# Normalising ahead of the attention pass: order of activations and roots on ScalarE, four pairs of banks for the products, row scaling on GpSimd

### Which function is being tuned?

```python
# second layer, its last part (z: node rows after a 128x64 product; statistics over all nodes)
z = (z - mu) * rsqrt(var + EPS) * gamma + beta
x = _layernorm(x + z * sigmoid(z), axis=-1)     # per node, over 64 features
# third layer, its first part
h = x @ weight + h_bias                         # then m = h[src] * attention, summed by dst
```

### Which lines change?

ScalarE first activates all 14 blocks in place, and only then takes the squares and roots of the blocks in turn. The products of block b go to one of four pairs of banks (b modulo 4) and start when that block is activated and the pair was given free by block b - 4. The scaling of the residual rows moves from VectorE (step 9 of 11) to GpSimd (the last step of 9, after the bias). The loops of this stage's turns are written out on ScalarE, VectorE and GpSimd. Activation and product have semaphores of their own.

```diff
-        d_norm = Turns("d_norm", 11, of=d_l1)
+        d_norm = Turns("d_norm", 9, of=d_l1)
+        s_silu, s_rows = sem("z_activated"), sem("z_rows_and_product")
...
-            with eng.Fori(1, DITERS) as i:
-                run(i, even + odd + late)
+            if written_out:
+                for i in range(1, DITERS):
+                    run(i, even + odd + late)
+            else:
+                with eng.Fori(1, DITERS) as i:
+                    run(i, even + odd + late)
...
+        def rows_at(b):
+            u = b % 4
+            return banks[:, 2 * u:2 * u + 2, :].rearrange("p b n -> p (b n)")[:, 0:BN]
+
+        def rows_and_products_of(u):
+            return rows_at(u).rearrange("p (t a f) -> p t a f", a=2, f=H)
...
+            if early:
+
+                def row_scale(b, h):
+                    return pool.tensor_tensor(tiles(resid, b), nod[:, h, 1, :, :], over_features(ln[:, h, 1, :]), ALU.mult)
+
+                turns(pool, d_norm, [(9, row_scale)], written_out=True)
             pool.wait_ge(s_table, tables + 1)
...
-                    turns(act, d_norm, [(1, silu_in_place), (5, ln_square), (7, ln_std)])
+                    for b in range(NB):
+                        silu_in_place(b, b % 2).then_inc(s_silu, 1)
+                    turns(act, d_norm, [(3, ln_square), (5, ln_std)], written_out=True)
...
-                    last = T.matmul(nb(h, t // 4)[:, (t % 4) * P:(t % 4 + 1) * P], feat[:, b * BN + t * P:b * BN + (t + 1) * P],
+                    last = T.matmul(rows_at(b)[:, t * P:(t + 1) * P], feat[:, b * BN + t * P:b * BN + (t + 1) * P],
                                     w_norm[:, :, :].rearrange("p a f -> p (a f)"), start=True, stop=True)
...
-                        d_norm.wait(pe, b // 2, b % 2, 2)
-                        done(rows_and_product(b, b % 2), d_norm, b % 2)
+                        pe.wait_ge(s_silu, b + 1)
+                        if b >= 4:
+                            pe.wait_ge(d_norm.turn[b % 2], (b // 2 - 2) * d_norm.steps + 8)
+                        rows_and_product(b, b % 2).then_inc(s_rows, 1)
...
                 def row_sum(b, h):
-                    return V.tensor_reduce(ln[:, h, 0, :], hi_lo(h, 0)[:, :, 0, :], AX.X, ALU.add)
+                    dve.wait_ge(s_rows, b + 1)
+                    return V.tensor_reduce(ln[:, h, 0, :], rows_and_products_of(b)[:, :, 0, :], AX.X, ALU.add)
...
-                    turns(dve, d_norm, [(3, row_sum), (4, row_center), (6, ln_var), (8, ln_rstd), (9, row_scale),
-                                        (10, product_scale), (11, product_bias)])
+                    turns(dve, d_norm, [(1, row_sum), (2, row_center), (4, ln_var), (6, ln_rstd), (7, product_scale),
+                                        (8, product_bias)], written_out=True)
+                    for h in range(2):
+                        dve.wait_ge(d_norm.turn[h], DITERS * d_norm.steps + 1)
```

More of the change, by code:

```diff
@@ L481, in halves, with turns @@
             return [t[lo:hi, h, j * HB:(j + 1) * HB] for j in range(2)]
-        def turns(eng, d, steps, place=lambda step: step, period=None):
+        def turns(eng, d, steps, place=lambda step: step, period=None, written_out=False):
             period = period or d.steps
@@ L1975, in row_sum @@
                 def row_sum(b, h):
-                    return V.tensor_reduce(ln[:, h, 0, :], hi_lo(h, 0)[:, :, 0, :], AX.X, ALU.add)
+                    dve.wait_ge(s_rows, b + 1)
+                    return V.tensor_reduce(ln[:, h, 0, :], rows_and_products_of(b)[:, :, 0, :], AX.X, ALU.add)
                 def row_center(b, h):
                     return V.scalar_tensor_tensor(nod[:, h, 1, :, :], over_features(ln[:, h, 0, :]), -1.0 / H,
-                                                  hi_lo(h, 0)[:, :, 0, :], ALU.mult, ALU.add)
-                def row_scale(b, h):
-                    return V.tensor_tensor(tiles(resid, b), nod[:, h, 1, :, :], over_features(ln[:, h, 1, :]), ALU.mult)
+                                                  rows_and_products_of(b)[:, :, 0, :], ALU.mult, ALU.add)
                 def product_scale(b, h):
                     stored(dve, d_l1, b, h)
-                    return V.tensor_tensor(nod[:, h, 0, :, :], hi_lo(h, 0)[:, :, 1, :], over_features(ln[:, h, 1, :]),
-                                           ALU.mult)
+                    return V.tensor_tensor(nod[:, h, 0, :, :], rows_and_products_of(b)[:, :, 1, :],
+                                           over_features(ln[:, h, 1, :]), ALU.mult)
                 def product_bias(b, h):
```

### What does the profiler show before the change?

The page is one execution under the profiler, slowest core; times in us unless marked ns, Lnnn a source line. Parts: engine busy times, 40 slices in busy tenths (PEclk is TensorE's granted clock), DMA queues, the critical chain, the costliest instruction groups (busy, mean ns, idle before and its releaser), DMA issues.

```text
span 9014.9 us, 163525 instructions
## 1 busy us (share of the span) xinstructions
PE 5434.1 (60%) x62971; PEld 4715.0 (52%) x62971; DVE 2921.7 (32%) x5181; ACT 1301.5 (14%) x1613; POOL 3562.5 (40%) x3543
## 2 busy tenths in 40 slices
PE   6999889933333333333652455544555455799999
PEld 6999779922222222222542344433444344799998
DVE  6999521111111111112863323332332332311111
ACT  4777510000000000000750000000000000000000
POOL 2111000056666666666725555555555555000000
PEclk9999899966666666666985666666666766899999
DMA  4444268733333332333831222222222222688887
GB/s 129 183 182 182 86 218 254 247 78 81 87 82 81 82 82 76 82 82 98 251 97 35 56 73 73 75 70 70 73 73 74 76 73 76 196 276 268 264 259 229
DMA packets 559779, 1155.29 MB, mean 128 GB/s; under 512 B 155247, under 2 KB 367217, under 8 KB 546465
## 3 DMA queue, kind: packets, MB, share of 16 engines
q1 hardware_dynamic: 234784, 794.54, 27.5%
q10 hardware_dynamic: 215616, 239.17, 8.2%
q0 software_dynamic: 108896, 114.33, 6.5%
HBM read 898.83 MB, written 248.88 MB: 127 GB/s over the span
## 4 chain that ended last, share of the span: by engine, by line
PE 36%; issue 26%; another core or an unknown queue 15%; DVE 5%; ACT 2%; POOL 1%; DVEq 1%; DMA 1%; ACTq 0%; POOLq 0%; SPq 0%; PEldq 0%
PE banks L859 18%; PE banks L953 10%; PE banks L963 5%; POOL gath L366 1%; DVE oneh L1014 1%; DVE area L1836 1%; DVE area L1894 1%; ACT gath L1383 1%; DVE oneh L1845 1%; ACT banks L1380 1%; PE banks L552 1%; PE banks L540 1%; PE banks L1543 1%; PE banks L1552 0%
## 5 line engine op out<-in xcount | busy, mean ns | idle before, releaser
L366 POOL DMA_INDIRECT gath<-tab_l,idx x3328 | 3145.1, 945 | 3296.1 <-DMA idx<-src_idx 1131.6
L1552 PE MATMUL banks<-area,ones 128*128 128x448 f32 (+1 forms) x1040 | 604.9, 752 | 1248.1 <-DVE area L1836 1050.8
L953 PE MATMUL banks<-area 128*128 128x128 f16 x4802 | 575.4, 247 | 894.6 <-issue 893.9
L1552 PEld LDWEIGHTS banks<-area,ones 128*128 128x128 f32 x1040 | 284.5, 285 | 1536.2 <-issue 1522.1
L953 PEld LDWEIGHTS banks<-area 128*128 128x128 fp8e4 x4802 | 356.6, 107 | 1095.2 <-issue 1091.2
L963 PE MATMUL banks<-oneh,gath 128*64 128x128 f32 x3328 | 581.2, 353 | 411.9 <-DMA gath<-tab_l,idx 349.8
L1836 DVE TENSOR_TENSOR area<-gath,banks 128x448 f32<-128x448 f32 (+1 forms) x256 | 138.6, 583 | 1992.2 <-remote 1194.1
L963 PEld LDWEIGHTS banks<-oneh,gath 128*64 128x64 f32 x3328 | 544.7, 188 | 439.0 <-DMA gath<-tab_l,idx 355.6
L825 ACT CAST wide<-banks 128x784 uint16<-128x784 f32 x784 | 651.5, 859 | 221.9 <-PE banks L782 221.9
L794 PE MATMUL banks<-feat,wide 128*128 128x129 f16 x9604 | 670.6, 220 | 0.3 <-ACT wide L825 0.3
L794 PEld LDWEIGHTS banks<-feat,wide 128*128 128x128 fp8e4 x9604 | 606.2, 97 | 0.5 <-issue 0.5
(11 more groups left out here) (257 smaller groups left out, 6169.2 us busy)
## 6 DMA issues: line engine op xcount, KB each, us to landing
gath<-counts SPq DMA_DIRECT2D x294, 784.0 KB, 4.5
oneh<-counts SPq DMA_DIRECT2D x294, 784.0 KB, 4.5
counts<-wide SPq DMA_DIRECT2D x98, 1568.0 KB, 5.2
gath<-counts ACTq DMA_DIRECT2D x98, 784.0 KB
area<-counts ACTq DMA_DIRECT2D x98, 784.0 KB
area<-edge_feat SPq DMA_DIRECT2D x128, 448.0 KB
gath<-tab_l,idx POOLq DMA_INDIRECT x3328
edge_h<-area ACTq DMA_DIRECT2D x128, 416.0 KB
```

What stands on the lines that cost most here:

```text
L366: pool.indirect_dma_start(out=to[:, h, c, 0:H], out_offset=None, in_=table[:, :], in_offset=bass.IndirectOffsetOnAxis(ap=idx[:, slot, c:c ...
L953: last = T.matmul(to, part_in[u].bitcast(f8)[:, t, s * P:(s + 1) * P], block_rows[:, k % 2, s, :, :].rearrange("p a f -> p (a f)"), start= ...
L1552: ins = T.matmul(bank[n][:, 0:(hi - lo) * H], ones[:, :], src[:, lo:hi, :].rearrange("p c f -> p (c f)"), start=first and lo == 0, stop=la ...
```

### How long did it take before?

| what | value |
|---|---|
| median of 3 runs | 7863.33 us (7859.17 to 7867.97) |
| span of the profiled execution | 9014.9 us |
| stage, first table load to the wait for its last store | 4637.07 to 4762.96 us |
| busy in 4637 to 4765 us: PE, DVE, ACT, POOL | 46.63, 50.44, 61.40, 0.00 us |
| granted TensorE clock in 4637 to 4765 us | 0.58 |

### What did the forecast say?

A ring of waits was taken to bound the stage; 17 us of activations, 52 us for seven pairs and about 3 us make 72 us in place of 126, so 7809 us, between 7794 and 7828 us 8 times in 10.

### Faster or slower?

The edit saved 0.79% of the run time.

| what | before | after |
|---|---|---|
| median of 4 runs | 7862.18 us (7859.17 to 7867.97) | 7799.72 us (7793.23 to 7808.06) |
| stage: start of the statistics' aggregation to start of the table's last store | 127.99 us | 69.51 us |
| aggregation to first gather of the attention pass | 139.65 us | 80.68 us |
| granted TensorE clock in the stage | 0.58 | 0.80 |

The ratio of the times is 0.9921, with a 95% interval of 0.9908 to 0.9934: 62.5 us less, 52 to 72 us by the interval. The stage alone became 127.99 - 69.51 = 58.5 us shorter, and the first gather came 59.0 us sooner, so within the interval the whole saving comes from inside the stage.

The account below looks back on a forecast made before the run.

Parts of the forecast that it names:

- A ring of waits bounds the stage, no engine does.: Through the whole stage, a chain of waits was claimed to set the pace: 126 us, 9 us a block.
- The attention pass can't gather before the last store, so the saving reaches the end nearly whole.: At the stage's end, the gather waits for the last store, so nearly all of the 54 us should be saved.
- 17 us of activations, then 52 us for seven pairs of blocks, 3 us for the rest: 72 us and 54 us less.: Stage after the change: 14 activations together, pairs at 7.5 us, first root's load and tail; 72 us in place of 126.
- GpSimd's scaling takes about 1.05 us and holds back the next row sum.: Last step of a block: 448 elements a partition in 1.05 us, delaying the same parity's next sum about 0.5 us.
- TensorE doesn't bind.: Products in the stage: TensorE needs 46.6 us for 14 blocks, 6.7 us a pair, from the stage's start on.
- Long handovers to GpSimd or the bringing in of written-out code could turn the gain into a loss.: Counter-case in the stage: 9 us more a block, 126 us in all, kernel some 7935 us; slower given 0.02.

### Why was the prediction right?

The main cause is that an activation no longer waits for the end of an earlier block. Before, ScalarE could activate a block only after VectorE had added the bias of the block two before it; activation, product, row sum and the earlier block's last steps made one ring of 8.95 us a block, in which each engine waited for the next. Activating ahead broke it: a block now takes 3.62 us, and the stage, from the aggregation of the statistics to the start of the table's last store, 69.5 us in place of 128.0. Where ScalarE activated only three blocks ahead, so that 22 of the 26 table loads stayed but the ring was broken, the kernel took 7807.2 us and the stage 80.1 us. Where the old order stayed and a square stood in for the root, so that 25 of the stage's 26 loads fell away but the ring stood, it took 7844.1 us and 112.7 us. So with the old order kept the loads account for 15.3 of 58.5 us, and the other 43.2 us came only with the new order. Part of these needs room to run ahead: with two pairs of banks for the products in place of four the stage was 11.0 us longer (80.5 us).

Point by point:

- *A ring of waits bounds the stage, no engine does.* Right, and shown by the two runs just told. The ring without the load came to 7.67 us a block, as the durations add up: activation and its handover 1.19, product and its handover 3.39, five VectorE steps 2.89, handover 0.20.
- *The attention pass can't gather before the last store, so the saving reaches the end nearly whole.* Right: 58.5 us in the stage, 59.0 us at the first gather, 62.5 us in the time (52 to 72 us by the interval).
- *17 us of activations, then 52 us for seven pairs of blocks, 3 us for the rest: 72 us and 54 us less.* The terms are the right ones, most of them a little too long: from the first table load to the last store 68.3 us passed, 57.6 us less than before. The load and the activations took 15.8 us, since the activations follow each other 1.03 us apart and not 1.13. A pair took 7.24 us where I wrote 7.5 (my own terms, 3.3 us of VectorE and 0.5 us of waiting a block, add up to 7.6): I counted every row operation whole, at 0.62 us, while independent ones begin 0.54 us apart in the trace, and the wait for GpSimd was 0.62 us and not 0.5. The rest took 1.8 us in place of 3.
- *GpSimd's scaling takes about 1.05 us and holds back the next row sum.* Right in kind: 0.94 us. What I didn't ask is whether the move pays. It doesn't: with the scaling left on VectorE the stage took 69.9 us, because the operation that VectorE gave away is about as long as its wait for GpSimd.
- *TensorE doesn't bind.* Right with four pairs of banks: 27.8 us busy of 69.5. With two pairs it did bind, and the row sums waited 24.0 us for it.
- *Long handovers to GpSimd or the bringing in of written-out code could turn the gain into a loss.* It didn't happen. GpSimd began 0.18 us after the bias had ended, and VectorE 0.04 us after GpSimd. What the written-out loops alone are worth was not tried, so a share of theirs in the 43.2 us is not excluded by a run. The traces leave little room for it: in the ring of the old order, which runs in a loop, no handover took more than 0.2 us, and from the bias to the next engine it was 0.18 us there as in the written-out code.

The loads were the tempting other story. The Trainium skill (ScalarE: Activation LUTs, What ACT_TABLE_LOAD costs) puts a switch of tables at about 2.66 us, 1283 ns of load and a drain; as an estimate from that page of the Trainium skill, the 24 loads that fell away would be 64 us, close to the 62.5 us gained. The trace agrees with the 1283 ns and shows no drain behind it: before the change a load that began at 4652.50 us ended at 4653.78 and its activation began at 4653.80. Nor is there one ahead of it: with ScalarE three blocks ahead, a square ended at 4319.10 us and the load behind it began at 4319.11. The advice of the Trainium skill (ScalarE: Activation LUTs, Table sets: the hidden batching unit) to batch activations by table set was sound here, but most of what it brought came through the waits and not through the loads: 15.3 us for 25 loads with the old order kept.

### What carries over to other kernels?

Where several engines each wait for the next, follow one block around and find the step that needn't wait: here the activation depended on nothing but its own input, and only the turn-taking tied it to the end of an earlier block. Give the steps behind it room for what was run ahead, too: with two pairs of banks in place of four, 11.0 of the 58.5 us were lost. Table loads saved should be priced by those that lie in the ring, not by their count. Moving an operation to an idle engine gains nothing where the owner then waits as long for the answer.

### What did the runs show that I had not expected?

TensorE was granted a faster clock for the same 196 instructions. Before, with a product every 8.95 us, the granted clock of the stage was 0.58 and a block's 14 instructions took 3.36 us; clock and length were the same with a square in place of the root, no loads between and a product every 7.67 us. After, with a product every 3.62 us, the granted clock was 0.88 from 4333 to 4376.6 us and a block's instructions took 1.80 us: mostly the upper of the clock's two levels (2.4 GHz) in place of the lower (1.2 GHz). The busy time by engine of the whole stage, kernel before (stretch us, length us, PE, PEld, DVE, ACT, POOL busy us with counts, granted clock, DMA share, GB/s):

```profile
4634.97:4762.96 127.99, 46.63 (x196) 42.75 (x196) 51.95 (x103) 61.69 (x69) 0.00 (x0) 0.58 0.11 26
```

The same of the kernel after:

```profile
4307.30:4376.81 69.51, 27.79 (x196) 25.91 (x196) 43.34 (x89) 29.50 (x45) 13.11 (x14) 0.80 0.19 45
```

Four pairs of banks made this harmless; with two pairs the product's length, swinging between 1.80 and 3.33 us with the clock, set the pace. The Trainium skill (TensorE: Matmul & The Clock Gate, Part 1) says that the chip lowers this clock when the engine is idle and raises it when it is kept busy. The traces agree as far as they go: the closer the products followed each other, the higher the clock granted in the stage. It was 0.58 with a product every 8.95 us (before) or 7.67 us (a square for the root), 0.63 with one every 5.48 us (three blocks ahead), 0.69 at 4.46 us on average (two pairs of banks), 0.75 at 3.71 us (the scaling on VectorE) and 0.80 at 3.62 us (after). This alone doesn't tell cause from effect: with two pairs of banks the clock itself sets the spacing.

GpSimd's scaling of 448 elements a partition took 936 ns where VectorE's same operation took 616 to 619 ns, 1.5 times as long. The Trainium skill (GPSIMD Engine Reference, 4.1 Engine selection) puts GpSimd at about twice VectorE's time for operations with two inputs; here it was less.
